# Row work in pieces, the query product ahead of the last heads, one key tile inside step 0, and more row sums on TensorE in two of four head groups

### What does this kernel compute?

```python
# x: (8, 512, 512), ctx: (8, 1601, 512); 16 heads of 32
def qdq(x):                                   # symmetric int8 rounding of each row
    s = max(max(abs(x), -1) / 127, 1e-8)
    return clip(round(x / s), -127, 127) * s
q = qdq(layernorm(x)) @ qdq(wq).T + bq
k, v = split(ctx @ wkv.T + bkv)
attn = softmax(q @ k.T / sqrt(32))            # 512 x 1601 of each batch and head
o = attn @ v
x = x + tanh(g_xattn) * (qdq(o) @ qdq(wp).T + bp)
x = x + tanh(g_ffn) * (experts(layernorm(x)) + shared(layernorm(x))) 
```

### What does the change do?

The table of TensorE sums gets an entry for each group: g = 1 has four such steps where it had three, g = 3 two where it had one. The scores of the next group's queries (and on a change of batch the transposed x and its scales) come ahead of the last heads of the old group; of the two key tiles of step 0 the second comes after the second score product. The statistics and the row maxima of x come in pieces over several steps, the row maxima of o group by group as its heads come in. The bias is added in two halves, and each output tile waits for its own. One context tile comes in each step from step 2 on, except that step 2 and step 12 have two. The high part of a key stack starts to load before the low part is there, and two context loads start earlier.

```diff
-PE_SUMS, FOURTH_PE_SUMS, LAST_PE_SUMS = (4, 8, KT - 1), (KT - 1,), (2, 4, 6, 8, 10, KT - 1)
-BIAS_STEP = 4
+PE_SUMS = ((4, 8, KT - 1), (3, 6, 9, KT - 1), (4, 8, KT - 1), (7, KT - 1))
+LAST_PE_SUMS = (2, 4, 6, 8, 10, KT - 1)
+BIAS_STEPS = (4, 8)
-CTX_AT = [2, 2, 3, 3, 4, 5, 6, 7, 8, 9, 10, 11, 12]
-X_STATS, X_STD, X_RSTD, X_NORM, X_SCALE, X_ROUND, X_CLIP, X_INT = 1, 3, 4, (5, 6), 8, (9, 10), (10, 11), (11, 12)
+CTX_AT = [2, 2, 3, 4, 5, 6, 7, 8, 9, 10, 11, 12, 12]
+X_STATS, X_STD, X_RSTD, X_NORM, X_AMAX, X_SCALE = (1, 2), 3, 4, (5, 6), {6: (0, 1), 7: (2,), 8: (3,)}, 8
+X_ROUND, X_CLIP, X_INT = (9, 10), (10, 11), (11, 12)
...
-def lead_tiles(b, g, kt):
+def early_tiles(b, g, kt):
     nb, ng = (b, g + 1) if g + 1 < GROUPS else (b + 1, 0)
     if kt or nb == B:
         return []
-    return (x_tiles(nb) if ng == 0 else []) + [("q", nb, ng)] + key_tiles(nb, ng)[0:2]
+    return (x_tiles(nb) if ng == 0 else []) + [("q", nb, ng)]
+
+def lead_tiles(b, g, kt):
+    nb, ng = (b, g + 1) if g + 1 < GROUPS else (b + 1, 0)
+    return key_tiles(nb, ng)[0:1] if nb < B and kt == 0 else []
...
+        if kt == 0:
+            tiles += key_tiles(nb, ng)[1:2]          # in fill_tiles
...
+def fill_after(b, g, kt, j):
+    fill = fill_tiles(b, g, kt)
+    if kt == 0:
+        return fill if j == SBANKS - 1 else []
+    return fill[len(fill) * j // GH:len(fill) * (j + 1) // GH]
...
             def stack_keys(b, g, heads):
-                wait_read(sp, "k", b, g, PIECES - 1)
+                sp.wait_ge(k_hi_ready, (group(b, g) + 1) * PIECES)
...
-                    for k, part in enumerate((k_hi, k_lo, k_hi)):
+                    for k, part in ((0, k_hi), (2, k_hi), (1, k_lo)):
+                        if part is k_lo:
+                            wait_read(sp, "k", b, g, PIECES - 1)
...
+                        if j == GH // 2 and g == GROUPS - 1 and b + 1 < B:
+                            for t in range(CT_SLOTS, CT_SLOTS + 2):
+                                context_in(b + 1, t)
...
-                fill = fill_tiles(b, g, kt)
+                for key in early_tiles(b, g, kt):    # so on TensorE and ScalarE; VectorE walks the same order
+                    tile(key)
                 if kt == 0 and s:
                     heads_of(s - 1)
                     sums_of(s - 1)
...
-                    for key in fill[len(fill) * j // GH:len(fill) * (j + 1) // GH]:
+                    for key in fill_after(b, g, kt, j):
                         tile(key)
...
+                for t in X_AMAX.get(at, ()):
+                    dve.wait_ge(x_normed, b * TT + t + 1)
+                    step.mark(V.tensor_reduce(out=amax[:, t:t + 1], in_=xin[:, t, :], op=ALU.max, axis=X_AXIS,
+                                              apply_absolute_value=True))
...
                 if at == O_SCALE:
-                    row_scales(work, so)
+                    step.mark(V.tensor_reduce(out=amax[:, :], in_=head_max[:, :, :], op=ALU.max, axis=X_AXIS))
+                    step.settle()
+                    scales_of_maxima(so)
...
                 wait_read(dve, "oT", b, g)
+                step.mark(V.tensor_reduce(out=head_max[:, :, g:g + 1], in_=work[:, :, g * P:(g + 1) * P], op=ALU.max,
+                                          axis=X_AXIS, apply_absolute_value=True))
+                step.settle()
...
-            def add_bias(b):
+            def add_bias(b, tiles):
                 pool.wait_ge(x_again, (b + 1) * DMA)
-                for t in range(TT):
-                    last = G.tensor_tensor(xin[:, t, :], xin[:, t, :], bp_row[:, :], ALU.add)
-                    if t < TT - 1:
-                        step.mark(last)
-                last.then_inc(x_biased, 1)
+                for t in tiles:
+                    G.tensor_tensor(xin[:, t, :], xin[:, t, :], bp_row[:, :], ALU.add).then_inc(x_biased, 1)
```

More of the change, by code:

```diff
@@ L80, in pe_sums @@
         return LAST_PE_SUMS
-    return FOURTH_PE_SUMS if n % GROUPS == GROUPS - 1 else PE_SUMS
+    return PE_SUMS[n % GROUPS]
 def pool_steps(n):
@@ L212, in __init__ @@
         for at in steps():
-            order += lead_tiles(*at) + fill_tiles(*at)
+            order += early_tiles(*at) + lead_tiles(*at) + fill_tiles(*at)
         order += head_tiles(B - 1, GROUPS - 1) + [("hT", 0, c) for c in range(DC)] + [("logitsT", 0), ("logits", 0)]
@@ L326, in build @@
         amax = sb("amax", [P, TT], FP32)
+        head_max = sb("head_max", [P, TT, GROUPS], FP32)
         sx = sb("sx", [P, TT], FP32)
@@ L636, in _ @@
                     if g == 2 and b + 1 < B:
-                        for t in range(CT_SLOTS, KT):
+                        for t in range(CT_SLOTS + 2, KT):
                             context_in(b + 1, t)
@@ L1194, in _ @@
                 s = step_of(b, g, kt)
-                fill = fill_tiles(b, g, kt)
+                for key in early_tiles(b, g, kt):
+                    tile(key)
                 if kt == 0 and s:
@@ L1249, in row_scales, with scales_of_maxima @@
                 step.settle()
+                scales_of_maxima(scale_out)
+            def scales_of_maxima(scale_out):
                 step.mark(V.tensor_scalar(scale_out[:, :], amax[:, :], 1.0 / 127.0, 1e-8, ALU.mult, ALU.max))
@@ L1311, in x_part @@
             def x_part(b, at):
-                if at == X_STATS:
-                    dve.wait_ge(x_in, (b + 1) * DMA)
-                    for t in range(TT):
+                if at in X_STATS:
+                    half = X_STATS.index(at)
+                    if half == 0:
+                        dve.wait_ge(x_in, (b + 1) * DMA)
+                    for t in HALF_TILES[half]:
                         step.mark(V.bn_stats(stats[:, t, :], xin[:, t, :]))
-                    aggregated(x_var_ready)
+                    if half == 1:
+                        aggregated(x_var_ready)
                 elif at == X_RSTD:
                     inverse_std(x_std_ready, b + 1, x_rstd_ready)
-                elif at == X_SCALE:
-                    dve.wait_ge(x_normed, (b + 1) * TT)
-                    row_scales(xin, sx)
+                for t in X_AMAX.get(at, ()):
+                    dve.wait_ge(x_normed, b * TT + t + 1)
+                    step.mark(V.tensor_reduce(out=amax[:, t:t + 1], in_=xin[:, t, :], op=ALU.max, axis=X_AXIS,
+                                              apply_absolute_value=True))
+                if at == X_SCALE:
+                    step.settle()
+                    scales_of_maxima(sx)
                     dve.sem_inc(x_inv_ready, 1)
@@ L1392, in tile @@
                     t = key[2]
-                    if t == 0:
-                        dve.wait_ge(x_biased, b + 1)
+                    dve.wait_ge(x_biased, b * TT + t + 1)
                     ps = full(dve, *key)
@@ L1443, in _ @@
                 s = step_of(b, g, kt)
-                for key in lead_tiles(b, g, kt) + fill_tiles(b, g, kt):
+                for key in early_tiles(b, g, kt) + lead_tiles(b, g, kt) + fill_tiles(b, g, kt):
                     tile(key)
@@ L1697, in _ @@
                     add_probs(step_of(b, g, kt))
-                if g == 0 and kt == BIAS_STEP and b:
-                    add_bias(b - 1)
-            add_bias(B - 1)
+                if g == 0 and kt in BIAS_STEPS and b:
+                    add_bias(b - 1, HALF_TILES[BIAS_STEPS.index(kt)])
+            add_bias(B - 1, range(TT))
             for f in range(B):
```

### What does the profiler show before the change?

How to read it: one execution, slowest core, us unless ns; L and a number is a source line. 1 busy time by engine, 2 the same in 40 slices (tenths; PEclk the granted TensorE clock), 3 DMA queues, 4 the chain that set the end, 5 groups by cost and what they waited for, 6 DMA issues and landing times.

```text
span 3008.7 us, 42796 instructions
## 1 busy us (share of the span) xinstructions
PE 2724.0 (91%) x14540; PEld 1138.2 (38%) x14540; DVE 1888.2 (63%) x3813; ACT 1365.0 (45%) x2436; POOL 1884.3 (63%) x1616
## 2 busy tenths in 40 slices
PE   6798999899889998999899899989999899998887
PEld 4323333333233323333333333333333244444666
DVE  5677667766776767676767776777677344343222
ACT  4256546644664456446645554565455520110111
POOL 1286776776667766867686767667768533424556
PEclk8999999999999989999999999989999999999999
DMA  4112112211221022102210311121110323233994
GB/s 144 29 47 54 25 36 75 56 23 36 75 56 39 20 77 57 39 19 79 62 47 10 97 46 36 36 79 38 37 51 23 112 92 126 71 119 124 323 276 76
DMA packets 146472, 215.55 MB, mean 72 GB/s; under 512 B 24856, under 2 KB 78104, under 8 KB 146256
## 3 DMA queue, kind: packets, MB, share of 16 engines
q1 hardware_dynamic: 130352, 195.92, 21.6%
q0 software_dynamic: 15904, 16.91, 3.1%
HBM read 126.49 MB, written 34.24 MB: 53 GB/s over the span
## 4 chain that ended last, share of the span: by engine, by line
PE 57%; DVE 12%; issue 10%; POOL 8%; DMA 6%; ACT 5%; SPq 1%; POOLq 0%; ACTq 0%; DVEq 0%
PE o_ps L950 9%; PE r_all L815 8%; PE s_ps L934 8%; POOL prob_acc L1683 7%; PE r_all L844 7%; DVE piece_max L1384 7%; PE r_all L854 6%; PE r_all L901 6%; DMA out_rows<-probs,slot_init 4%; ACT probs L1175 3%; PE r_all L919 3%; PE sum_ps L963 2%; PE r_all L1035 1%; PE r_all L833 1%; PE sum_ps L971 1%
## 5 line engine op out<-in xcount | busy, mean ns | idle before, releaser
L1683 POOL TENSOR_TENSOR prob_acc<-prob_acc,probs 128x512 f32<-128x512 f32 x1196 | 1495.9, 1284 | 287.5 <-ACT probs L1175 286.6
L1175 ACT ACTIVATE probs<-s_ps 128x512 f32<-128x512 f32 (+1 forms) x1664 | 935.0, 596 | 724.9 <-PE s_ps L934 681.9
L1384 DVE TENSOR_REDUCE piece_max<-r_all 128x1 f32<-128x400 f32 (+1 forms) x2048 | 1028.0, 566 | 114.6 <-PE r_all L854 110.0
L854 PE MATMUL r_all<-k_flat,q_stack 96*128 96x400 f16 (+1 forms) x2048 | 593.0, 347 | 98.2 <-DVE piece_max L1384 34.8
L934 PE MATMUL s_ps<-q_stack,k_flat 97*128 97x512 f16 (+1 forms) x1664 | 623.8, 393 | 42.6 <-ACT probs L1175 36.8
L950 PE MATMUL o_ps<-probs,v_sb 128*32 128x512 f32 (+1 forms) x3328 | 456.1, 621 | 20.1 <-ACT probs L1175 20.1
L934 PEld LDWEIGHTS s_ps<-q_stack,k_flat 97*128 97x128 f16 (+1 forms) x1664 | 157.7, 99 | 590.7 <-ACT probs L1175 409.3
L1680 POOL COPY prob_acc<-probs 128x512 f32<-128x512 f32 x128 | 72.8, 612 | 470.0 <-PE sum_ps L971 356.5
L854 PEld LDWEIGHTS r_all<-k_flat,q_stack 96*128 96x128 f16 x2048 | 203.9, 100 | 368.8 <-DVE piece_max L1384 142.5
L1715 POOL DMA_INDIRECT slot_rows<-payload,slot x128 | 125.6, 981 | 234.8 <-DVE slot L1582 160.9
L901 PE MATMUL r_all<-probs,k_flat 128*128 128x512 f32 x448 | 197.9, 597 | 3.2 <-DVE sum_sb L1544 2.6
(11 more groups left out here) (248 smaller groups left out, 2747.4 us busy)
## 6 DMA issues: line engine op xcount, KB each, us to landing
k_flat<-k_hi SPq DMA_DIRECT2D x256, 100.1 KB, 2.2
ctx_raw<-in_ctx SPq DMA_DIRECT2D x96, 256.0 KB, 3.0
xin<-in_x SPq DMA_DIRECT2D x16, 1024.0 KB, 5.7
k_flat<-k_lo SPq DMA_DIRECT2D x128, 100.1 KB, 2.2
q_stack<-q_hi SPq DMA_DIRECT2D x256, 32.0 KB, 1.9
x_rows<-xin SPq DMA_DIRECT2D x8, 1024.0 KB, 4.7
h_rows<-work SPq DMA_DIRECT2D x8, 1024.0 KB, 5.3
v_sb<-x_rows SPq DMA_DIRECT2D x8, 1024.0 KB, 6.2
```

What stands on the lines that cost most here:

```text
L854: last = nc.tensor.matmul(ps[:, 0:w], q_stack[0:KSPLIT, g % 2, j, qt * P:(qt + 1) * P], k_stack[0:KSPLIT, g % 2, j, at:at + w], start=True ...
L1175: nc.scalar.activation(probs[0:w, slot, j, :], s_ps[j % SBANKS][0:w, :], ACT.Exp).then_inc(probs_ready, 1)
L1384: V.reduce_max(piece_max[:, j * TT + qt, i:i + 1], ps[:, 0:PIECE[i]], X_AXIS).then_inc(free_of(*key), 1)
L1683: last = G.tensor_tensor(prob_acc[:, j, :], prob_acc[:, j, :], probs[:, slot, j, :], ALU.add)
```

### What were the times without the change?

| what | value |
|---|---|
| time, median of 3 runs | 3001.45 us (2999.52 to 3010.63) |
| span of the profiled execution (no other time is given for it) | 3008.7 us |
| mean granted TensorE clock over the span | 0.966 of full speed |
| PE (TensorE matmul) busy | 2724.0 us, 91% |
| DVE (VectorE) busy | 1888.2 us, 63% |
| POOL (GpSimd) busy | 1884.3 us, 63% |
| ACT (ScalarE) busy | 1365.0 us, 45% |
| chain of waits that ended last, by engine | PE 57%, DVE 12%, issue 10%, POOL 8%, DMA 6%, ACT 5% |

### What happened to the run time?

New time over old: 0.963, so faster.

The changed kernel takes 2896.27 us (median of 4 runs, 2893.31 to 2898.52), the kernel before, run beside it, 3006.04 us: a ratio of 0.963, 95% interval 0.960 to 0.966, so 110 us less. Forecast were 2955 us and a range of 2905 to 3000 us. The direction was right, the size less than half of what came.

The account below looks back on a forecast made before the run. TensorE was taken to set the pace, with only its idle time to win. Per batch 6.0 (waits) - 2.1 (sums) + 1 (GpSimd) + 1 (clock), about 6 us, 46 us in all: 3001 - 46 = 2955 us, range 2905 to 3000 us.

Parts of the forecast that it names:

- The order of step 0: Step 0 of each group: filling TensorE's waits of 0.76 and 0.74 us wins 1.5 us a group, 6.0 us a batch.
- The sums: Two added TensorE sums of about 1.04 us each cost 2.1 us a batch; GpSimd loses adds in g = 1 and 3.
- the second term, the limit: GpSimd in g = 3, at 69.4 of 72 us, is a second limit; taking it away counts 1 us.
- One us of clock a batch: Granted clock of 0.94 and 0.93 in g = 1 and 2, at most some 4 us each; counted 1 us.
- its idle time, and no more: TensorE sets the pace; only its idle time, about 24 us in a batch of 291 us, can be won.
- The pieces and loads: Pieces of row work move VectorE's time and add little; fewer stalls before clock falls, within the 1 us of clock.
- The way to the other side: Filled waits return at the next exponential, added sums stay: 8 times 2.1 us slower, 3018 us; chance of slower 0.11.

### Why the forecast had the direction and less than half of the size

**The main cause.** The change took 110 us off because TensorE waits less and spends less time at half its clock: by the profile 67 us less idle time, and 59 us less full-clock time withheld (102 to 43 us), against some 14 us for added sums. By parts of the change there are two nearly equal ones. The order of step 0 (query product ahead of the last heads, one key tile between the scores) was worth 60 us put alone on the kernel before and 50 us when it alone was undone. The maxima of o taken by group, the bias in halves, one context tile per step and the earlier loads were together worth 51 us: undone together, the kernel took 2947.3 us for 2896.3. The other two parts nearly cancel: with the order alone the kernel took 2946.0 us, with the order, the pieces of x and the new table of sums 2947.3 us.

**The order of step 0: right.** The forecast read two waits of 0.76 and 0.74 us at each group's start and took 1.5 us for each of four groups, 6.0 us a batch. The runs gave 50 to 60 us in all, and the wait before the third score product returned with 0.74 us when the order was put back.

**The sums: near in size, in part by luck.** Forecast were 2.1 us a batch for two more sums, less 1 us for the GpSimd limit they take away, some 9 us net over eight batches. With the former table of sums the kernel was 10 us faster, and TensorE 14.5 us less busy. But the second term, the limit, was not there: ScalarE waited 54 us for GpSimd with the new table and 55 us with the old one. That GpSimd's work and its first wait filled 69.4 of 72 us did not make it a limit: a wait for the last sum product is not work, and with the old table g = 3 was even 1.0 us shorter (65.6 for 66.6 us).

**One us of clock a batch, out of "its idle time, and no more": wrong.** This is the step that failed. The forecast took TensorE's idle time, 24 us a batch, as all that can be won, and counted 1 us a batch for a higher clock, 8 us in all. The cap alone, some 190 us, would not have kept the forecast small; the clock term did. The clocks of 0.94 and 0.93 that it read in two groups are 3.8 and 5.0 us a batch, about 70 us in eight, and it took about a ninth of that without working out the share. TensorE's busy time held work at half the clock: 18 matmuls in a 5 us window at a granted clock of 0.50 against 34 in the next one at full clock. The mean granted clock rose from 0.966 to 0.985, and the time withheld fell from 102 to 43 us: 59 us, seven times what was counted, and by this count some 50 of the 64 us that the forecast fell short. The Trainium skill, page "TensorE: Matmul & The Clock Gate", section "HAM oscillation — how this bites in real kernels", reckons the penalty as half of the time spent at the lower level; the matmul counts of these windows agree.

**The pieces and loads: no term but the 1 us of clock.** The forecast said of the pieces that they move VectorE's time and add little to it, and it gave the maxima of o, the bias and the context and key loads no term of their own; the latter were worth 51 us together. It did not ask how long TensorE waits behind a whole piece, with only four banks to run ahead in, or for a load. In the kernel before TensorE waited 1.90 us behind the statistics of x, 0.71 us with the pieces; with the maxima of o, the bias and the loads undone it waited up to 1.9 us in g = 0 and 4.6 us for a context load in g = 2. The chance to see it was in the trace: the chain of waits of the kernel before runs through the reduction for the maxima of o (2.20 us) and the statistics (2.39 us).

**Waits and clock do not add up part by part.** Undone one at a time, context tiles, maxima of o with bias, and key loads cost 7.5, 8 and 13 us; together 51 us. The withheld clock rose by 5, 10 and 6 us singly and by 36 us with the three together (medians of four executions). The pieces of x, whose whole statistics stood right ahead of a fall of the clock in the kernel before, gave nothing measurable there alone, and cost 7 us undone: with them alone the clock fell behind a 1.78 us wait for a key load, where a wait of 1.80 us at the same place had left it at 1.00. The Trainium skill, in the same "TensorE: Matmul & The Clock Gate", section "A second HAM failure mode: psum-queue depth-cycling", tells of short idle times between groups of matmuls that go round PSUM banks and let the clock swing between its two levels; this trace agrees, with a wait of 1.90 us and 3.1 of 5 us busy ahead of a stretch at 0.50.

**The way to the other side** (filled waits come back at the next exponential, 3018 us) did not happen in the main: TensorE's idle time fell by 67 us in all, and by 39 us with the order alone. One new wait of 0.69 us stands ahead of the early x transposes at the change of batch that was read.

**What stays open.** Which pair among the maxima of o, the bias, the context tiles and the key loads holds the clock up was not tried, nor the bias apart from the maxima. In the kernel before, g = 1 of the batch at mid-trace had the lowest clock (0.90). No single part undone brought that back (0.97 or more in each case), and with the order alone it was already 0.95 while g = 2 fell from 0.98 to 0.95; so its recovery is not put down to any one part. What decides whether a wait of 1 to 2 us lowers the clock is not shown.

### What carries over to other kernels?

Before taking an engine's busy time as a floor, read its clock in windows of a few us: at half the clock, "100% busy" holds half the work, and a gap ahead of such a stretch can be worth its own length and the slow stretch behind it. When many small waits are taken out together, price the clock once for the whole and not part by part; here undoing parts singly undercounted it. And where one engine drains the banks of another, look at the length of its longest single piece and not only at its sum: 2.46 us of statistics in a row went with a wait of 1.90 us, 1.28 us with one of 0.71 us.

### What did the runs show of the hardware that was not expected?

- Short waits went with falls of the clock among work that never stopped for longer: three of the four falls in one batch of the kernel before stand behind waits of 1.90, 1.95 and 2.55 us, the fourth behind none over 0.63 us.
- The same wait can lower the clock or not: a wait for a key load of 1.80 us left it at 1.00, one of 1.78 us at the same place in another version was followed by 5 us at 0.53. Likewise 3.90 of 5 us busy was followed by a stretch at 0.50, 3.73 and 3.82 of 5 us after the change by 1.00.
- A part that shortens a wait in one group can move the fall of the clock into the next: with x's pieces alone g = 1 went from 0.90 to 0.92 and g = 2 from 0.98 to 0.95, and the time stayed as it was.
